# Fewer shared-expert groups among the routed experts, and one piece at every expert

## The chip, the cores and the metric

The kernel runs on one core of one Trainium2 chip. The metric is device time in microseconds (us) from the start of the program to its end on that core. Three runs of the kernel before gave 2823.65, 2825.2 and 2827.7 us, a median of 2825.2 us. The profile is of one execution.

## The reference, cut to what matters

The input is `x`, 2 x 2048 tokens of 256 numbers, in float32. Four layers follow one another, each added to `x`: an attention, a mixture of experts, a state-space layer, and the same mixture of experts again with the same weights. The change touches the mixture alone, and so acts twice in a run.

```python
logits = x @ router_w.T;  probs = softmax(logits)
topk_w, topk_ids = top_k(probs, 8)              # 8 of 64 experts for each token
x_buf = zeros((E * C + 1, 256)).at[idx].set(x[tok])      # C = 128 places an expert
g = einsum('ecd,edf->ecf', xb, w_gate);  u = einsum('ecd,edf->ecf', xb, w_up)
y = einsum('ecf,efd->ecd', silu(g) * u, w_down)          # f = 192
routed = segment_sum(y[safe] * weight, tok)
gu = x @ ws_gate_up                              # the shared expert: every token
shared = (silu(gu[:, :192]) * gu[:, 192:]) @ ws_down
return routed + shared
```

## The kernel before, in words

A mixture layer (`ffn`, L1751) has three parts. `phase_route` normalises the tokens, picks eight experts for each and loads the weights of the first 14 routed experts. `phase_experts` (L1320) does the expert products. `phase_merge` (second mixture only) adds the routed sums to `x` and stores it; after the first mixture the state-space layer begins with that addition. Below, "first mixture" has tiles named f1e_ and "second mixture" f2e_.

`phase_experts` has two kinds of work. The shared expert goes over all 4096 tokens, in N = 8 groups of 512. The routed experts are 64 steps, one for each expert, with up to 128 tokens each.

It begins with a stage that this text calls the opening. VectorE (DVE) searches for the first 128 tokens of each expert in 16 index searches (L1535) and turns the result into a list of token numbers, `ids`, with a transpose on TensorE on the way (L1659). During the search TensorE does the first AHEAD = 4 shared groups: for each, four products of 512 columns by two halves (L1622) and the down products (L1612). ScalarE (ACT) applies SiLU or copies (L1490), GpSimd (POOL) multiplies (L1438) and adds to `x` (L1429). On TensorE's queue the transpose for `ids` stands behind the down products of the first half of the last of these groups.

Then come the 64 experts. For expert n:

- POOL gathers the rows of the tokens of expert n + 7 with an indirect DMA (L1445), once expert n - 1 has been weighed, and then scatters the result of expert n - 1 with an indirect DMA that adds into one of two sums in memory (L1453). The scatter waits until the result is weighed and until the scatter two before it has landed. These two issues are all that POOL does there.
- TensorE transposes the gathered rows of expert n + 1 (L1671), makes the gate and up products of expert n (L1695), then a piece of the shared expert if there is one at n, then the down product of expert n - 1 (L1679).
- ACT copies the transposed rows (L1515) and applies SiLU (L1525, L1526). DVE multiplies (L1589, L1591) and weighs (L1560). DVE has a ring of six results, so weighing expert n waits for the landing of the scatter of expert n - 6.
- SyncE (SP) loads the weights of expert n + 14 once the down product of expert n is done, in four DMAs (L1020, L1022, L1023).

The shared groups that the opening leaves, AMONG = N - AHEAD of them, are cut into PIECES = 6 pieces each: gate and up product of one half of the columns (pieces 0 and 1), of the other half (2 and 3), the down product of the first half of the tokens (4) and of the second (5). Pieces 0 to 3 are four matmul records of 512 columns (L1643), pieces 4 and 5 eight records of 256 columns (L1651). ACT has a SiLU at pieces 0 and 2 (L1508), DVE a product at pieces 1 and 3 (L1574) and an addition to `x` at pieces 4 and 5 (L1580). `piece_at(n)` (L1400) tells which piece stands at expert n: with FIRST = 1 and APART = 2 the 24 pieces stand at experts 1, 3, 5, ... 47, and experts 48 to 63 have none. All engines use the same function.

Of the kernel before, what the change touches and what calls it, by code (L numbers as in the profile page):

```python
# [1319 lines left out]
def phase_experts(nc, tag, x_sb, ident, order, xnT_all, table, sums, expert_weights):  # L1320
# [10 lines left out]
    HT = TILES // 2  # L1331


    AHEAD = 4
    AMONG = N - AHEAD
    PIECES = 2 * FC + 2
    FIRST, APART = 1, 2
    with ExitStack() as ctx:
        m = Mem(nc, ctx, tag)
        where = m.sb("where", [P, CAP], U32)  # L1340
# [58 lines left out]

        def piece_at(n):  # L1400

            i, off = divmod(n - FIRST, APART)
            return divmod(i, PIECES) if off == 0 and 0 <= i < AMONG * PIECES else None

        @block.sync
        def _(sp):
# [8 lines left out]
        def _(pool):  # L1415
# [8 lines left out]
            def shared_add(n):  # L1424

                for h in range(2):
                    pool.wait_ge(s_y_ready, v(n * 2 + (h + 1)))
                    rows = x_sb[:, bass.ds(v(n * 2) + HT * h, 2), :]
                    pool.tensor_tensor(rows, rows, s_y[:, h, :].rearrange("p (t d) -> p t d", t=2), ALU.add)\  # L1429
                        .then_inc(s_added, 1)  # L1430

            def shared(n, s, turn, ahead):
                for c in range(FC):
                    pool.wait_ge(s_out, v(n * 4 + (c + 3)))
                    if not early(n, 2):

                        pool.wait_ge(s_down, v(n * 2 - 2))
                    pool.tensor_tensor(s_hh[:, s, c, :], s_gu[:, s, c, :], s_gu[:, s, FC + c, :], ALU.mult)\  # L1438
                        .then_inc(s_hh_ready, 1)
                if not early(n, 1):  # L1440
                    shared_add(n - 1)
            def gather(n):
                if n >= XR:
                    pool.wait_ge(y_ready, n - XR + 1)
                pool.indirect_dma_start(out=xg[n % XR][:, :], out_offset=None, in_=table[:, :],  # L1445
                                        in_offset=bass.IndirectOffsetOnAxis(ap=ids[:, n:n + 1], axis=0))\
                    .then_inc(x_in[n % XR], 16)

            def scatter(n):
                pool.wait_ge(y_ready, n + 1)  # L1450
                if n >= 2:
                    pool.wait_ge(summed[n % 2], 16 * (n // 2))
                pool.indirect_dma_start(out=sums[n % 2][:, :],  # L1453
                                        out_offset=bass.IndirectOffsetOnAxis(ap=ids[:, n:n + 1], axis=0),
                                        in_=y[n % R][:, :], in_offset=None, compute_op=ALU.add)\
                    .then_inc(summed[n % 2], 16)

            for n in range(AHEAD):
                shared(n, n % 2, n // 2, AHEAD - 1 - n)
            pool.wait_ge(ids_ready, 1)  # L1460
            for n in range(LEAD):
                gather(n)
            shared_add(AHEAD - 1)
            for n in range(EXPERTS):
# [5 lines left out]
            scatter(EXPERTS - 1)  # L1470
            pool.wait_ge(s_added, 2 * AHEAD)
            for q in range(2):
# [3 lines left out]
        def _(act):  # L1476
            def shared_y(n, h):
                act.wait_ge(s_down, v(n * 2 + (h + 1)))
                if not early(n, 1):

                    act.wait_ge(s_added, v(n * 2 + (h - 1)))
                act.activation(s_y[:, h, :], pY[:, h, :], ACT.Copy).then_inc(s_y_ready, 1)

            def shared(n, s, turn, ahead):
                for f in range(2 * FC):
                    act.wait_ge(s_gated, v(n * 4 + (f + 1)))
                    if not early(n, 2):

                        act.wait_ge(s_hh_ready, v(n * 2 - 2))
                    act.activation(s_gu[:, s, f, :], s_bank[f], ACT.Silu if f < FC else ACT.Copy).then_inc(s_out, 1)  # L1490
                    if f % 2 and not early(n, 1):
                        shared_y(n - 1, f // 2)
            for n in range(AHEAD):
                shared(n, n % 2, n // 2, AHEAD - 1 - n)
# [23 lines left out]
            for n in range(EXPERTS):  # L1518
                if n + 1 < EXPERTS:
                    copy_x(n + 1)  # L1520
                act.wait_ge(gated, n + 1)
                if n >= 2:
                    act.wait_ge(hh_ready, 2 * (n - 1))

                act.activation(sg[H:P, n % 2, 0:2 * CAP], pG[0:H, n % 2, 0:2 * CAP], ACT.Silu).then_inc(silu_ready, 1)  # L1525
                act.activation(sg[0:H, n % 2, 2 * CAP:3 * CAP], pG[H:P, n % 2, 0:CAP], ACT.Silu).then_inc(silu_ready, 1)  # L1526
                if piece_at(n):
                    piece(*piece_at(n))

        @block.vector  # L1530
        def _(dve):
# [52 lines left out]
            for n in range(EXPERTS):  # L1584
                q = n % 2
                dve.wait_ge(silu_ready, 2 * n + 2)
                if n >= 2:
                    dve.wait_ge(down, n - 1)
                dve.tensor_tensor(hh[0:H, q, :, :].rearrange("p c n -> p (c n)"), sg[H:P, q, 0:2 * CAP],  # L1589
                                  pG[H:P, q, CAP:3 * CAP], ALU.mult).then_inc(hh_ready, 1)  # L1590
                dve.tensor_tensor(hh[H:P, q, 0, :], sg[0:H, q, 2 * CAP:3 * CAP], pG[0:H, q, 2 * CAP:3 * CAP],  # L1591
                                  ALU.mult).then_inc(hh_ready, 1)
                if piece_at(n):
                    piece(*piece_at(n))
                if n >= 1:
                    weigh(n - 1)
# [154 lines left out]
def ffn(nc, io, tag, x_sb, ident, table, sums, out):  # L1751
    with ExitStack() as ctx:
        m = Mem(nc, ctx, tag)
        order = m.sb("order", [P, TOK // 2 + CAP])
        xnT_all = m.sb("xnT_all", [P, DC, TOK])
        expert_weights = ExpertWeights(m, io)
        phase_route(nc, io, tag + "r", x_sb, ident, table, order, xnT_all, expert_weights)
        phase_experts(nc, tag + "e", x_sb, ident, order, xnT_all, table, sums, expert_weights)
    if out is not None:
        phase_merge(nc, tag + "m", x_sb, sums, out)  # L1760
# [669 lines left out]
```

## Time and profile before

| what | value |
|---|---|
| median of three runs | 2825.2 us |
| profiled execution, its own time | 2823.65 us |
| its span | 2821.7 us |
| TensorE busy (PE) | 2386.1 us, 85% |
| VectorE busy (DVE) | 2258.6 us, 80% |
| ScalarE busy (ACT) | 1691.3 us, 60% |
| GpSimd busy (POOL) | 961.9 us, 34% |

The shares are means over stages with different limits: attention takes about the first half, the first mixture lies around 1596 to 1857 us of the span, the state-space layer follows, and the second mixture lies around 2514 to 2775 us. What the change does is to be read inside the two mixtures. In the rows below, PEclk is the TensorE clock that was granted, as a share of 2.4 GHz (0.5 is 1.2 GHz), and the DMA share is how busy the 16 DMA engines were, which can pass 1 where transfers overlap. A matmul in float32 stands in the trace as two records.

### The profile page before, as it was taken

The numbers are of one execution on the slowest core, as the hardware profiler recorded it, in microseconds if no ns is written. First come the engines' busy times: TensorE is split into PE (matmuls) and PEld (weight loads), VectorE is DVE, ScalarE is ACT, GpSimd is POOL, SyncE is SP. The second block draws the span as 40 slices with busy tenths as digits, with TensorE's granted clock in tenths as the row PEclk, the third lists the DMA queues.
The fourth block names the chain that finished last, engine by engine and source line by source line (L and its number), as shares of the span: only waits on it lengthen the run. The fifth ranks groups of instructions, "written<-read, shape, count | busy, mean of one in ns | idle before, by whom it ended". The sixth has DMA issues, their size and how long they took to land. (4 is left out here: it accounts for less than half of the span.)

```text
span 2821.7 us, 45555 instructions
## 1 busy us (share of the span) xinstructions
PE 2386.1 (85%) x14814; PEld 1060.6 (38%) x14814; DVE 2258.6 (80%) x3705; ACT 1691.3 (60%) x3462; POOL 961.9 (34%) x729
## 2 busy tenths in 40 slices
PE   8898999999999999999986799917476676679991
PEld 5322222222222222222225478812122222357881
DVE  7898999999999999999924844428799999785443
ACT  3347888888888888888881433306556556443330
POOL 4500000000000000000020277772499999426772
PEclk9879999999999999999997799957799999879996
DMA  4505111111111111111145469981234333245997
GB/s 152 145 24 177 43 34 50 50 36 40 50 50 36 40 50 50 32 44 50 28 132 186 142 162 270 234 124 28 55 112 113 105 112 110 85 142 153 272 239 204
DMA packets 255163, 293.69 MB, mean 104 GB/s; under 512 B 39120, under 2 KB 210448, under 8 KB 254928
## 3 DMA queue, kind: packets, MB, share of 16 engines
q1 hardware_dynamic: 213664, 235.09, 28.7%
q0 software_dynamic: 33104, 46.42, 8.9%
q10 hardware_dynamic: 8160, 9.32, 1.0%
q8 instruction: 115, 1.88, 0.3%
q14 instruction: 120, 0.98, 0.1%
HBM read 223.35 MB, written 66.75 MB: 103 GB/s over the span
## 5 line engine op out<-in xcount | busy, mean ns | idle before, releaser
L746 DVE TENSOR_REDUCE att_mx<-att_pR 128x1 f32<-128x512 f32 x2048 | 1266.2, 683 | 32.7 <-PE att_pR L786 32.7
L729 ACT ACTIVATE att_probs<-att_pS 128x512 f32<-128x512 f32 x2048 | 1064.0, 603 | 230.1 <-PE att_pS L816 229.9
L833 PE MATMUL att_pA<-att_probs,att_vh 128*17 128x512 f32 x4096 | 539.1, 598 | 12.6 <-ACT att_acc_sb L710 12.2
L816 PE MATMUL att_pS<-att_q,att_k 64*128 64x512 bf16 x1344 | 458.4, 379 | 0.6 <-DMA att_q<-att_nmT 0.4
L2299 PE MATMUL sc_pY<-sc_hc,all_ident 128*128 128x512 f32 x512 | 261.1, 634 | 126.9 <-DVE sc_hc L2256 102.8
L2165 POOL TENSOR_TENSOR sc_bh<-ssm_du,sc_b 128x1024 f32<-128x1024 f32 x128 | 297.7, 2358 | 8.9 <-DVE sc_hc L2256 4.7
L673 POOL TENSOR_TENSOR att_neg<-att_mx,att_minus 128x16 f32<-128x16 f32 x32 | 7.1, 221 | 842.4 <-DVE att_mx L754 842.4
L786 PE MATMUL att_pR<-head_k,head_q 64*128 64x512 bf16 x704 | 257.7, 403 | 14.3 <-PEq L72 7.4
L816 PE MATMUL att_pS<-head_q,head_k 64*128 64x512 bf16 (+1 forms) x1408 | 263.6, 380 | 0.2
L816 PE MATMUL att_pS<-att_qs,att_ks 64*128 64x512 bf16 x1344 | 260.6, 377 | 0.3
L786 PE MATMUL att_pR<-att_ks,att_qs 64*128 64x512 bf16 x672 | 259.3, 386 | 0.0
L786 PE MATMUL att_pR<-att_k,att_q 64*128 64x512 bf16 x672 | 258.9, 385 | 0.4 <-DVE att_mx L746 0.4
L2246 DVE TENSOR_TENSOR_SCAN sc_bh<-sc_pD,sc_carry,sc_bh 128x1024 f32<-128x1024 f32 x96 | 222.3, 2341 | 1.7 <-ACT sc_bh L2212 1.7
L2299 PEld LDWEIGHTS sc_pY<-sc_hc,all_ident 128*128 128x128 f32 x512 | 91.8, 196 | 276.7 <-DVE sc_hc L2256 140.6
L786 PEld LDWEIGHTS att_pR<-att_ks,att_qs 64*128 64x128 bf16 x672 | 62.3, 93 | 334.7 <-DVE att_mx L746 311.5
L816 PEld LDWEIGHTS att_pS<-att_q,att_k 64*128 64x128 bf16 x1344 | 124.0, 93 | 89.4 <-ACT att_probs L729 15.8
L786 PEld LDWEIGHTS att_pR<-head_k,head_q 64*128 64x128 bf16 x704 | 66.3, 94 | 235.7 <-DVE att_mx L746 209.2
L666 POOL COPY att_vh<-all_v 128x256 f32<-128x256 f32 x32 | 12.6, 397 | 414.0 <-PE att_pA L833 414.0
L833 PEld LDWEIGHTS att_pA<-att_probs,att_vh 128*17 128x17 f32 x4096 | 69.0, 95 | 141.5 <-issue 76.9
L1453 POOL DMA_INDIRECT expert_sum<-f2e_y,f2e_ids x64 | 101.4, 1584 | 28.3 <-issue 13.2
L1453 POOL DMA_INDIRECT expert_sum<-f1e_y,f1e_ids x64 | 101.4, 1584 | 26.0 <-issue 18.4
L816 PEld LDWEIGHTS att_pS<-head_q,head_k 64*128 64x128 bf16 (+1 forms) x1408 | 85.4, 94 | 62.1 <-ACT att_probs L729 7.2
(320 smaller groups left out, 3595.7 us busy)
## 6 DMA issues: line engine op xcount, KB each, us to landing
sc_b<-scan_rows SPq DMA_DIRECT2D x128, 256.0 KB
f_wgu<-in_w_gate SPq DMA_DIRECT2D x128, 192.0 KB
f_wgu<-in_w_up SPq DMA_DIRECT2D x128, 192.0 KB
expert_sum<-att_zeros SPq DMA_DIRECT2D x4, 4224.0 KB, 21.2
f_wd<-in_w_down SPq DMA_DIRECT2D x128, 128.0 KB
sc_c<-scan_rows SPq DMA_DIRECT2D x40, 256.0 KB
head_q<-query_parts SPq DMA_DIRECT2D x132, 64.0 KB, 2.2
head_k<-key_parts SPq DMA_DIRECT2D x132, 64.0 KB, 2.2
```

What stands on the lines that cost most here:

```text
L666: pool.tensor_copy(vh[s][:, :, 0:DK], src.rearrange("p n t d -> p (n t) d")).then_inc(v_in, 1)
L673: pool.tensor_tensor(neg[:, :], mx[:, :], minus[:, :], ALU.mult).then_inc(neg_ready, 1)
L729: act.activation(probs[:, k % (2 * HALF), :], bank(place(k)), ACT.Exp, scale=float(DK) ** -0.5).then_inc(expd, 1)
L746: dve.tensor_reduce(mx4[s][:, k // QC, k % QC:k % QC + 1], pR[:, (s + k) % 3, :], AX.X, ALU.max).then_inc(maxed, 1)
L786: pe.matmul(pR[:, (s + k) % 3, :], q[rows, t * P:(t + 1) * P], kk[rows, c * GROUP:(c + 1) * GROUP], start=True, stop=True).then_inc(row_sc ...
L816: mm = pe.matmul(bank(place(k)), kk[rows, t * P:(t + 1) * P], q[rows, c * GROUP:(c + 1) * GROUP], start=not half, stop=bool(half))
L833: mm = pe.matmul(pA[32 * c:32 * c + DK + 1, :], vh[s][:, t, :], probs[:, (HALF * g + j) % (2 * HALF), :], start=(t == 0), stop=(t == KT - ...
L1453: pool.indirect_dma_start(out=sums[n % 2][:, :], out_offset=bass.IndirectOffsetOnAxis(ap=ids[:, n:n + 1], axis=0), in_=y[n % R][:, :], in_ ...
L2165: pool.tensor_tensor(bh[k % H_RING][:, :, :], du[:, :, col(b, k)], b_sb[s][:, :].rearrange("p (a n) -> p a n", a=1).to_broadcast([P, DC, S ...
L2246: dve.tensor_tensor_scan(both, pD[:, k % D_RING, :, :].rearrange("p c n -> p (c n)"), both, 0.0 if k < STATES else carry[:, 0, n:n + 1], A ...
L2299: mm = pe.matmul(pY[:, c, :], ident[:, :], hc[hc_slot(k)][:, c, :], start=(n == 0), stop=(n == STATES - 1))
```

## The change

Two constants and the function that places the pieces are changed. AHEAD goes from 4 to 5, so that the opening does five shared groups and the stage among the experts three. Pieces stand at every expert from 1 on instead of at every second one: 18 pieces at experts 1 to 18, and none at 19 to 63.

```diff
-    AHEAD = 4
+    AHEAD = 5
     AMONG = N - AHEAD
     PIECES = 2 * FC + 2
-    FIRST, APART = 1, 2
+    FIRST = 1
...
         def piece_at(n):
 
-            i, off = divmod(n - FIRST, APART)
-            return divmod(i, PIECES) if off == 0 and 0 <= i < AMONG * PIECES else None
+            i = n - FIRST
+            return divmod(i, PIECES) if 0 <= i < AMONG * PIECES else None
```

On TensorE, in the opening of the first mixture, this is the difference (L1622 are gate and up products, L1612 down products of the shared expert, L1659 the transpose for `ids`):

```order
 L1612 MATMUL f1e_pY<-f_s_wd,f1e_s_hh 128x256 x4
 L1622 MATMUL f1e_pG<-f_xnT_all,f_s_wgu 96x512 x4
+L1612 MATMUL f1e_pY<-f_s_wd,f1e_s_hh 128x256 x4
+L1622 MATMUL f1e_pX<-f_xnT_all,f_s_wgu 96x512 x4
+L1612 MATMUL f1e_pY<-f_s_wd,f1e_s_hh 128x256 x4
+L1622 MATMUL f1e_pG<-f_xnT_all,f_s_wgu 96x512 x4
 L1612 MATMUL f1e_pY<-f_s_wd,f1e_s_hh 128x256 x8
 L1659 MATMUL f1e_pI<-all_ident,f1e_slots 128x64
```

A whole group of 8 gate and up products and 8 down products now stands ahead of the transpose.

On POOL, at the same place, L1438 are the products and L1429 the additions of the shared expert, L1445 the first seven gathers:

```order
 L1438 TENSOR_TENSOR f1e_s_hh<-f1e_s_gu 96x512 x2
 L1429 TENSOR_TENSOR all_x<-all_x,f1e_s_y 128x512 x2
+L1438 TENSOR_TENSOR f1e_s_hh<-f1e_s_gu 96x512 x2
+L1429 TENSOR_TENSOR all_x<-all_x,f1e_s_y 128x512 x2
 L1445 DMA f1e_xg<-token_table,f1e_ids 128x320 x7
 L1429 TENSOR_TENSOR all_x<-all_x,f1e_s_y 128x512 x2
```

Two products and two additions come ahead of the gathers. Behind them the gathers and scatters of the 64 experts stand on POOL as they stood.

On TensorE among the experts, this is the first difference (L1695 gate and up products of an expert, L1643 a piece, L1679 the down product, L1671 the transposes of the next expert's rows):

```order
 L1671 MATMUL f1e_pX<-all_ident,f1e_xg 128x128 x2
 L1695 MATMUL f1e_pG<-f1e_xT,f_wgu 128x128 x6
-L1679 MATMUL f1e_pY<-f_wd,f1e_hh 128x256 x2
-L1671 MATMUL f1e_pX<-all_ident,f1e_xg 128x128 x2
-L1695 MATMUL f1e_pG<-f1e_xT,f_wgu 128x128 x6
 L1643 MATMUL f1e_pI<-f_xnT_all,f_s_wgu 96x512 x2
 L1679 MATMUL f1e_pY<-f_wd,f1e_hh 128x256 x2
 L1671 MATMUL f1e_pX<-all_ident,f1e_xg 128x128 x2
 L1695 MATMUL f1e_pG<-f1e_xT,f_wgu 128x128 x6
```

The expert without a piece that stood between two pieces is gone from there; it stands behind the last piece.

## Rows read from the trace of the kernel before

**Rows 1.** Stretches: engines' busy us (instructions), granted clock, DMA share, GB/s.

```profile
1656.00:1806.00 150.00, 150.00 (x946) 128.30 (x945) 65.48 (x154) 51.09 (x143) 117.49 (x92) 1.00 1.04 270
1806.00:1840.00 34.00, 33.75 (x250) 32.02 (x249) 16.44 (x42) 14.25 (x42) 26.05 (x21) 1.00 0.73 161
2100.00:2150.00 50.00, 33.21 (x75) 12.10 (x75) 50.00 (x31) 32.26 (x81) 48.95 (x22) 1.00 0.44 112
```

**Rows 2.** Timeline, TensorE, experts 0 to 4: start, us, what [idle before].

```profile
1646.33 2.64 PE L1695 MATMUL f1e_pG<-f1e_xT,f_wgu 128*128 128x128 f32 x12
1648.76 0.63 PE L1671 MATMUL f1e_pX<-all_ident,f1e_xg 128*128 128x128 f32 x2
...
1653.66 1.50 PE L1695 MATMUL f1e_pG<-f1e_xT,f_wgu 128*128 128x128 f32 x12
...
1656.10 1.50 PE L1695 MATMUL f1e_pG<-f1e_xT,f_wgu 128*128 128x128 f32 x12
1657.43 1.88 PE L1643 MATMUL f1e_pI<-f_xnT_all,f_s_wgu 128*96 128x512 f32 x4
...
1660.25 1.50 PE L1695 MATMUL f1e_pG<-f1e_xT,f_wgu 128*128 128x128 f32 x12
```

**Rows 3.** Timeline, POOL, end of the first mixture's experts.

```profile
1810.30 1.59 POOL L1453 DMA_INDIRECT expert_sum<-f1e_y,f1e_ids  x1 [0.30 <-issue]
1812.19 0.99 POOL L1445 DMA_INDIRECT f1e_xg<-token_table,f1e_ids  x1 [0.31 <-issue]
1813.65 1.59 POOL L1453 DMA_INDIRECT expert_sum<-f1e_y,f1e_ids  x1 [0.46 <-DVE f1e_y L1560]
...
1817.24 1.59 POOL L1453 DMA_INDIRECT expert_sum<-f1e_y,f1e_ids  x1 [0.71 <-DMA expert_sum<-f1e_y,f1e_ids]
...
1821.71 1.59 POOL L1453 DMA_INDIRECT expert_sum<-f1e_y,f1e_ids  x1 [1.59 <-DMA expert_sum<-f1e_y,f1e_ids]
...
1834.47 1.59 POOL L1453 DMA_INDIRECT expert_sum<-f1e_y,f1e_ids  x1 [0.30 <-issue]
1836.36 0.99 POOL L1445 DMA_INDIRECT f1e_xg<-token_table,f1e_ids  x1 [0.30 <-issue]
1837.65 1.59 POOL L1453 DMA_INDIRECT expert_sum<-f1e_y,f1e_ids  x1 [0.30 <-issue]
...
1855.84 1.55 POOL L1453 DMA_INDIRECT expert_sum<-f1e_y,f1e_ids  x1 [1.08 <-DMA expert_sum<-f1e_y,f1e_ids]
```

**Rows 4.** Timeline, DVE, the last weighing of the first mixture.

```profile
1846.12 0.48 DVE L1560 TENSOR_SCALAR f1e_y<-f1e_pY,f1e_xg 128x256 f32<-128x256 f32 x1 [0.76 <-PE f1e_pY L1679]
```

**Rows 5.** Timeline, TensorE, the opening of the first mixture.

```profile
1616.48 3.60 PE L1622 MATMUL f1e_pX<-f_xnT_all,f_s_wgu 128*96 128x512 f32 x8
...
1626.81 3.60 PE L1622 MATMUL f1e_pX<-f_xnT_all,f_s_wgu 128*96 128x512 f32 x8
...
1637.73 1.99 PE L1612 MATMUL f1e_pY<-f_s_wd,f1e_s_hh 96*128 96x256 f32 x8 [0.43 <-POOL f1e_s_hh L1438]
1640.33 0.28 PE L1659 MATMUL f1e_pI<-all_ident,f1e_slots 64*128 64x64 f32 x1 [0.60 <-DVE f1e_slotf L1547]
```

**Rows 6.** Timeline, POOL: first gather and first scatter, first mixture.

```profile
1641.61 1.10 POOL L1445 DMA_INDIRECT f1e_xg<-token_table,f1e_ids  x1 [1.48 <-DVE f1e_ids L1553]
...
1655.64 1.65 POOL L1453 DMA_INDIRECT expert_sum<-f1e_y,f1e_ids  x1 [0.30 <-issue]
```

**Rows 7.** Timeline, DVE, the product of a piece.

```profile
1659.41 0.68 DVE L1574 TENSOR_TENSOR f1e_s_hh<-f1e_s_gu,f1e_pI 96x512 f32<-96x512 f32 x1 [0.33 <-issue]
```

**Rows 8.** Timeline, POOL, second mixture: scatters 0, 8, 47 and 55.

```profile
2574.13 1.64 POOL L1453 DMA_INDIRECT expert_sum<-f2e_y,f2e_ids  x1 [0.30 <-issue]
...
2602.56 1.59 POOL L1453 DMA_INDIRECT expert_sum<-f2e_y,f2e_ids  x1 [1.24 <-DVE f2e_y L1560]
...
2729.83 1.59 POOL L1453 DMA_INDIRECT expert_sum<-f2e_y,f2e_ids  x1 [0.30 <-DVE f2e_y L1560]
...
2755.33 1.59 POOL L1453 DMA_INDIRECT expert_sum<-f2e_y,f2e_ids  x1 [0.30 <-issue]
```

**Rows 9.** Timeline, SyncE's queue, two loads of one expert's weights, start of each.

```profile
1798.46 0.55 SPq L1020 DMA_DIRECT2D f_wgu<-in_w_gate  x1
...
1800.89 0.60 SPq L1020 DMA_DIRECT2D f_wgu<-in_w_gate  x1
```

## The prediction, on record before the changed kernel ran

> **What bounds the kernel now.** I began with the page's busy shares, which cannot decide here since they mix stages, and went on to busy time by stretch. Among the experts TensorE is busy in every one of 150 us, at the full clock, and POOL in 117.49; the DMA share is 1.04 at 270 GB/s [rows 1]. That makes TensorE look like the bound. The timeline tells more. Where TensorE has no piece, an expert takes it 2.44 us (from 1653.66 to 1656.10), with a piece 4.15 us (from 1656.10 to 1660.25), so a piece costs 1.71 us and a pair of one with and one without 6.59 us, 3.29 an expert [rows 2].
>
> POOL has a pace of its own. Near the end, with nothing to wait for, a scatter follows the last one by 3.18 us (1834.47 to 1837.65): 1.59 for the scatter, 0.99 for the gather and twice 0.30 of issue [rows 3]. So POOL needs 3.18 us an expert and TensorE on average 3.29 while there are pieces. The spacing of the pieces holds the two in balance. After expert 48 TensorE goes at 2.44 and POOL stays at 3.18 or more: the last weighing starts at 1846.12 [rows 4], the last scatter at 1855.84 [rows 3]. The end of the stage is POOL's, nearly 10 us behind the rest. The mixture ends when that scatter has landed, so the sum below follows the scatters.
>
> **The opening.** A shared group takes TensorE 10.33 us there (1616.48 to 1626.81) [rows 5]. The fifth is put ahead of the transpose for `ids`. TensorE sat idle 0.60 us before that transpose, waiting for DVE [rows 5], so the index search covers 0.6 of the 10.33 and no more; the 16 searches had just hidden the four groups. The transpose comes 9.7 us later, and with it the first gather, which waited for `ids` [rows 6]. POOL has two products and two additions more, but they go at TensorE's pace: POOL had been idle 1.48 us before its first gather [rows 6], and with its own work 10.3 us and `ids` 9.7 us later, 0.9 us of that idle time is left. ACT's four activations and two copies are smaller still. Cost: +9.7 us a mixture. The bounds are 9.0 and 10.4: the small waits between engines may shift, and no row makes them larger than one or two of these idle times.
>
> **The experts with pieces.** All 18 pieces now stand in a row. I checked what each waits for. The closest case is piece 4, which needs DVE's product of piece 3, formerly two experts back and now one. DVE makes it right behind TensorE's piece, while TensorE has a down product, two transposes and six more products, 2.44 us, before it reaches piece 4. That hides DVE's product of 0.68 us with the 0.33 ahead of it [rows 7]. ACT's SiLUs have as much room. So each step takes 4.15 us, and POOL, which needs 3.18, waits 0.97 us in each of them. It cannot use the time: it gathers at most seven experts ahead and can scatter only what is weighed. Scatters 0 to 17 therefore span 17 x 4.15 = 70.6 us.
>
> **The experts without pieces.** From expert 19 TensorE could go at 2.44, but POOL still needs 3.18. POOL starts this stretch with no lead, so scatters 17 to 55 take at least 38 x 3.18 = 120.8 us. TensorE runs ahead until the gathers and the ring of six results stop it, around expert 33 by the difference of 0.74 us an expert; from there it waits. Scatters 0 to 55 come to 191.4 us. Before, they took 1837.65 - 1655.64 = 182.0 us in the first mixture [rows 3, 6] and 2755.33 - 2574.13 = 181.2 us in the second [rows 8]. (The last gather is expert 63's and stands ahead of scatter 55.) That is +9.4 and +10.2 us. In words: half of 48 experts used to give POOL 3.29 us; now 18 give it too much and the rest too little. The last eight scatters wait for one another's landing and stay as they are, 18.2 us.
>
> What TensorE sheds, 6 pieces of 1.71 us = 10.3 us, counts for nothing, since TensorE is not last. A later waiter is not needed to see that: its work is already done when POOL ends.
>
> **Waits for landings.** A scatter waits for the one two before it. Once pieces are over and weights are still loading, TensorE's pace of 2.44 lets SP send loads back to back; a load takes SP 2.43 us (1798.46 to 1800.89) [rows 9]. In the first mixture that stretch shows what it does: scatters at 1813.65, 1817.24 and 1821.71 wait up to 1.59 us, and three intervals from 1810.30 average 3.80 us, 0.62 above the pace [rows 3]. In the second mixture scatters 47 to 55 take 25.50 us, 3.19 each, so the same burst costs nothing there, and scatters 8 to 47, where POOL is mostly behind, 127.27 us or 3.26 each, 0.08 above the pace [rows 8]. Loads will now run while about 26 scatters of the free stretch are made. The ends are 26 x 0.0 = 0 and 26 x 0.62 = 16 us a mixture. I take 3 us, near the second mixture's 0.08 (2 us) with a little for the burst, because the 39 intervals are the longer row.
>
> Here a rule bears. The Trainium skill ("DMA: Bandwidth & Descriptors", Queues, rings and completion order) says that a DMA engine takes turns between the queues that have work, a packet at a time. By it a deep queue of weight loads doubles a scatter's wait at worst and does not let it grow with the depth of the queue. The sum by that rule is nearer 3 than 16 us; no row here shows a long flood, so I leave the upper end in.
>
> **The sum.** Twice 9.7 for the openings, 9.4 and 10.2 for POOL's pace, twice 3 for landings: +45.0 us. On the profiled execution's own 2823.65 us that is 2868.7. The median of the runs shown is 1.6 us higher, so I forecast 2870 us. The forecast's own bounds: 2 x 9.0 + 19.6 + 0 = 38 gives 2862 and 2 x 10.4 + 19.6 + 2 x 8 = 56 gives 2881.
>
> **The rivals.**
>
> *TensorE sets the end.* If the stage followed TensorE, each mixture would gain 6 x 1.71 = 10.3 and pay 9.7: -0.6, in all 2824, no change. It decides if POOL can do an expert in 2.44 us or has a lead that lasts. For it speaks TensorE's share of 150 of 150 us [rows 1]. Against it speaks POOL's steady 3.18 us with only the 0.30 of issue between its instructions, and its being last by nearly 10 us [rows 3, 4]. The Trainium skill ("Perfetto Trace Analysis", Identifying the Most-Contended Engine) would have one optimise the engine with the highest occupancy, which by the stretch's row is TensorE. The order of the last instructions speaks the other way. Chance 4%, half of one of them for an actual gain.
>
> *The flood of loads is heavy.* POOL pays 0.62 us on each of 26 scatters: 16 instead of 3 us a mixture, 2870 + 26 = 2896. For it: the three intervals of the first mixture [rows 3]. Against it: the second mixture. Chance 11%.
>
> *The clock falls.* From expert 33 on TensorE waits 0.74 of every 3.18 us. After its wait for the first gather it ran at 1.2 GHz: twelve records of the gate and up products took 2.64 us against 1.50 [rows 2]. All of an expert at that level is about 2 x 2.44 = 4.9 us, above POOL's 3.18. Were half of 30 experts like that, a mixture would lose 15 x 1.7 = 26 us: 2922. Against it: in the state-space layer TensorE is busy 33.21 of 50 us and keeps the full clock [rows 1], and a TensorE that is slower than POOL has no gaps left. The Trainium skill ("TensorE: Matmul & The Clock Gate", A second HAM failure mode: psum-queue depth-cycling) tells of a kernel whose short idle times between groups made the clock go up and down; that is this rival. Chance 3%.
>
> *The fifth group is hidden.* If the index search left room, only 19.6 + 6 remain: 2851. Against it: 0.60 us of idle time, no more [rows 5]. Chance 3%.
>
> **How the numbers follow.** The forecast has 79%. The range from 2857 to 2888 holds nearly all of it and the near part of the heavy flood. A measurement of this kernel can tell about 0.2%, 5.6 us. Slower by more: 79 + 11 + 3 + 3 = 96%, of which I give 1 back for what I have not thought of, 95%. The same: 3%. Faster: 2%.
>
> **What would show it.** In the changed kernel's profile the transpose for `ids` stands 9.7 us later and TensorE has no idle time before it. Products of experts 2 to 19 follow one another by 4.15 us. POOL waits for the weighing in each step up to scatter 17, then its scatters follow by 3.18 to 3.3 us up to scatter 55, and TensorE begins to wait for gathers or for free results around expert 33. The last scatter lies some 22 us later than before, counted from the start of the mixture. I am wrong if POOL's interval drops below 3.18 us, if TensorE shows no waits in the second half, or if DVE or ACT holds a piece up so that a step with a piece takes more than 4.15 us.

## The result, and the profile after

The changed kernel takes 2875.0 us (median of four timed runs, 2873.8 to 2881.4), the kernel before 2826.3 us beside it: a ratio of 1.0177, 95% interval 1.0162 to 1.0192 (the two medians alone give 1.0172). The forecast was 2870 us, with a range of 2857 to 2888. The change makes the kernel 1.8% slower.

The profiled execution took 2875.3 us, that of the kernel before 2823.65. The table sets them side by side, in us.

| stretch | before | after | difference |
|---|---|---|---|
| first mixture, first index search to last scatter | 259.4 | 283.1 | +23.7 |
| second mixture, the same | 258.4 | 284.1 | +25.7 |
| from the one to the other (state-space layer and routing) | 659.3 | 662.9 | +3.6 |
| before the first mixture | 1596.4 | 1595.3 | -1.1 |

The two mixtures make +49.4 us, and the medians differ by 48.7. The +3.6 us between them is no effect of the change: that stretch took 657.5 to 662.9 us in the profiles of the fourteen kernels of this study, in no order.

TensorE in the opening of the first mixture, from the timeline of the changed kernel (start, us, what [idle before]), which answers to [rows 5]:

```profile
1595.32 6.25 PE L1622 MATMUL f1e_pX<-f_xnT_all,f_s_wgu 128*96 128x512 f32 x8 [5.45 <-PEq L72]
...
1625.50 3.60 PE L1622 MATMUL f1e_pX<-f_xnT_all,f_s_wgu 128*96 128x512 f32 x8
...
1635.82 3.60 PE L1622 MATMUL f1e_pX<-f_xnT_all,f_s_wgu 128*96 128x512 f32 x8
...
1646.61 1.99 PE L1612 MATMUL f1e_pY<-f_s_wd,f1e_s_hh 96*128 96x256 f32 x8 [0.29 <-POOL f1e_s_hh L1438]
1648.53 0.28 PE L1659 MATMUL f1e_pI<-all_ident,f1e_slots 64*128 64x64 f32 x1
```

A group still takes 10.32 us, and the idle time ahead of the transpose is gone: by the time TensorE comes to it, DVE's part is ready. The transpose stands 53.2 us after the first product of the opening (1595.32 to 1648.53). Before, it was 43.9 us (1596.45 to 1640.33).

POOL in the same mixture, from its timeline (scatters 0, 1, 17, 18, 29, 55 and 63), which answers to [rows 3, 6]:

```profile
1663.83 1.65 POOL L1453 DMA_INDIRECT expert_sum<-f1e_y,f1e_ids  x1 [0.30 <-issue]
1666.74 1.00 POOL L1445 DMA_INDIRECT f1e_xg<-token_table,f1e_ids  x1 [1.25 <-DVE f1e_y L1560]
1668.04 1.58 POOL L1453 DMA_INDIRECT expert_sum<-f1e_y,f1e_ids  x1 [0.30 <-issue]
...
1734.46 1.59 POOL L1453 DMA_INDIRECT expert_sum<-f1e_y,f1e_ids  x1 [0.30 <-issue]
1736.35 0.99 POOL L1445 DMA_INDIRECT f1e_xg<-token_table,f1e_ids  x1 [0.30 <-issue]
1737.65 1.59 POOL L1453 DMA_INDIRECT expert_sum<-f1e_y,f1e_ids  x1 [0.30 <-issue]
...
1775.64 1.59 POOL L1453 DMA_INDIRECT expert_sum<-f1e_y,f1e_ids  x1 [0.30 <-issue]
...
1860.27 1.59 POOL L1453 DMA_INDIRECT expert_sum<-f1e_y,f1e_ids  x1 [0.30 <-issue]
...
1878.44 1.55 POOL L1453 DMA_INDIRECT expert_sum<-f1e_y,f1e_ids  x1 [1.08 <-DMA expert_sum<-f1e_y,f1e_ids]
```

While there are pieces, POOL sits idle about 1.25 us ahead of each gather, 0.30 of issue and the rest a wait for DVE's weighing. At scatter 17 that stops, and from there 3.18 us separate two scatters where nothing else holds them. Scatters 0 to 17 take 70.6 us, 17 to 55 take 125.8, and the last eight 18.2.

The engines' busy time by stretch in the changed kernel (busy us and instructions of PE, PEld, DVE, ACT, POOL, where PEld are TensorE's weight loads; granted clock, DMA share, GB/s), which answers to [rows 1]:

```profile
1656.00:1733.00 77.00, 77.00 (x432) 61.51 (x431) 30.31 (x68) 23.21 (x63) 49.18 (x39) 0.98 0.85 203
1733.00:1770.00 37.00, 34.39 (x250) 31.93 (x249) 16.63 (x42) 14.11 (x42) 28.08 (x22) 1.00 1.07 299
1770.00:1822.00 52.00, 42.17 (x287) 35.79 (x285) 19.01 (x48) 16.55 (x48) 40.37 (x33) 1.00 1.03 270
```

In the first stretch TensorE is full and POOL busy in 49 of 77 us. In the third POOL is busy in 40 of 52, which with the 0.30 of issue is nearly all it can be, and TensorE has 10 us of gaps. The waits view of 1766 to 1870 says what ended them (us in total, times, longest):

```profile
PE f1e_pX L1671 <- DMA f1e_xg<-token_table,f1e_ids: 16.0, 19, 1.9
```

TensorE waits for gathers that POOL, at its own pace, has not issued early enough. The first such wait, at 1762.83, is in the step of expert 31, for the rows of expert 32.

### The profile page after: what moved, and what is told of

Same layout as the page of the kernel before. It is cut to its first block and busy times, and to the rows that moved or that the text cites. A ratio compares the mean times of both kernels' runs of the same rounds, so it can differ in the third digit from the quotient of the medians.

```text
span 2873.5 us, 45573 instructions
## 1 busy us (share of the span) xinstructions
PE 2403.4 (84%) x14814; PEld 1057.4 (37%) x14814; DVE 2253.8 (78%) x3697; ACT 1695.9 (59%) x3470; POOL 971.8 (34%) x737
## 5 line engine op out<-in xcount | busy, mean ns | idle before, releaser
L1589 DVE TENSOR_TENSOR f2e_hh<-f2e_sg,f2e_pG 64x256 f32<-64x256 f32 x64 | 27.1, 423 | 120.0 <-ACT f2e_sg L1526 120.0
L1589 DVE TENSOR_TENSOR f1e_hh<-f1e_sg,f1e_pG 64x256 f32<-64x256 f32 x64 | 27.1, 423 | 118.9 <-ACT f1e_sg L1526 118.9
```

## The experiments

All were run beside the kernel before. "Pieces" are placed by `piece_at`.

**Only the placing of the pieces.**

```diff
-    FIRST, APART = 1, 2
+    FIRST, APART = 1, 1
```

> Of the change only the placing: four shared groups in the opening, 24 pieces at experts 1 to 24. Theory (POOL's 3.18 us an expert sets the stage, and it loses 0.97 us in each step of 4.15 us that it can't make up): openings as before; scatters 0 to 23 take 23 x 4.15 = 95.5 us, scatters 23 to 55 take 32 x 3.18 = 101.8 us and some 5 us of waits for landings, 202 us against 182; +20 to 21 us a mixture, 2867 us in all. Rival (TensorE's sum of work sets the end, and the order of the pieces is of no weight): 2826 us, as before.

Measured: 2866.9 us, ratio 1.0160 (1.0144 to 1.0175), +43 us. Scatters 0 to 55 took 201.7 and 202.4 us. That is the theory's time. The rival, 2826 us, falls: the order of the pieces alone costs 43 us.

**Only the fifth group.**

```diff
-    AHEAD = 4
+    AHEAD = 5
```

> Of the change only the fifth group: 18 pieces at experts 1, 3, ... 35. Theory: opening +9.3 us a mixture; scatters 0 to 35 at 3.29 us (115.2 us), then 20 x 3.18 = 63.6 us and 1 to 2 us of waits, 180 to 181 us against 182 and 181; +7 to 8.5 us a mixture, about 2842 us. Rival (TensorE's sum): +9.3 - 10.3 = -1 us a mixture, 2824 us.

Measured: 2842.9 us, ratio 1.0075 (1.0059 to 1.0091), +19 us. Scatters 0 to 55 took 181.6 and 182.2 us. The time is the theory's; the rival, 2824 us, falls. The six pieces less give POOL nothing, since the time they free is TensorE's. What POOL waits for DVE's weighing ahead of its gathers tells the two parts apart. First mixture, waits view, the kernel with only the placing changed, then that with only the fifth group (us, times, longest):

```profile
POOL f1e_xg L1445 <- DVE f1e_y L1560: 30.4, 26, 1.3
```

```profile
POOL f1e_xg L1445 <- DVE f1e_y L1560: 4.4, 11, 0.5
```

The two parts alone come to +62 us and together to +49, because with five groups only 18 steps of 4.15 us are left of the 24: six waits of 0.97 us less in each mixture are 11.6 us.

**Five groups, a piece at every third expert.**

```diff
-    AHEAD = 4
+    AHEAD = 5
...
-    FIRST, APART = 1, 2
+    FIRST, APART = 1, 3
```

> Five groups in the opening, 18 pieces at experts 1, 4, ... 52. TensorE's mean with pieces is 2.44 + 1.71 / 3 = 3.01 us, below POOL's 3.18. Theory: POOL sets the pace from the first expert on: 55 x 3.18 = 174.9 us for scatters 0 to 55 and 3 to 4 us of waits, 3 us less than before; with +9.3 of the opening +6 us a mixture, 2838 us. Rival (waits for landings grow when weights load at a higher rate): 182 us or more, 2845 us.

Measured: 2840.9 us, ratio 1.0068 (1.0052 to 1.0083). Scatters 0 to 55 took 180.4 and 179.9 us, between the two theories: POOL sets the pace, but it meets 5 us of waits above its 174.9 and not 3.

**Four groups, two pieces in five experts.** This was meant to beat both kernels.

```diff
-            i, off = divmod(n - FIRST, APART)
-            return divmod(i, PIECES) if off == 0 and 0 <= i < AMONG * PIECES else None
+            at = [FIRST + 5 * i // 2 for i in range(AMONG * PIECES)]
+            return divmod(at.index(n), PIECES) if n in at else None
```

> Four groups in the opening as before, 24 pieces at experts 1, 3, 6, 8, 11, ... 58, two in five. TensorE's mean is 2.44 + 0.4 x 1.71 = 3.12 us. Theory: POOL sets the pace throughout, 174.9 us and 3 to 4 us of waits for scatters 0 to 55, 3 us a mixture less than before: 2820 us. Rival (a POOL that is always behind only meets more waits for landings, as its 3.26 us in the second mixture): within 2 us of before, 2825 us.

Measured: 2826.4 us, ratio 1.0001 (0.9991 to 1.0010). The theory's 3 us a mixture did not come; the rival was right. In the first mixture POOL's scatters wait more for landings than in the kernel before, where the same row reads 5.7 us in 5 times:

```profile
POOL expert_sum L1453 <- DMA expert_sum<-f1e_y,f1e_ids: 8.9, 8, 1.5
```

A POOL that hardly has to wait for TensorE waits for its own scatters instead.

**The changed kernel without later weight loads.**

```diff
-            for n in range(WR, EXPERTS):
+            for n in range(0):
...
-                pe.wait_ge(w_in[w], 64 * (n // WR + 1))
+                pe.wait_ge(w_in[w], 64)
```

> The changed kernel without the loads of the weights of experts 14 to 63, which use what lies in the 14 slots; no other work is left out. Theory (scatters wait for landings because weight loads fill the DMA engines): scatters 17 to 55, 125.8 and 126.8 us in the changed kernel, come down to 38 x 3.18 = 121 us; -5 to -6 us a mixture, 2864 us. Rival (that excess comes from DVE or TensorE handing results over late): no more than 1 us, 2874 us.

Measured: 2861.7 us, ratio 1.0130 (1.0111 to 1.0149), 13 us less than the changed kernel; in the profiled executions 11 of them lie in the two mixtures. POOL's timeline in this kernel, scatters 17 and 55, and what the trace says of its scatters' landing:

```profile
1733.38 1.59 POOL L1453 DMA_INDIRECT expert_sum<-f1e_y,f1e_ids  x1 [0.30 <-issue]
...
1854.52 1.59 POOL L1453 DMA_INDIRECT expert_sum<-f1e_y,f1e_ids  x1 [0.30 <-DVE f1e_y L1560]
```

```profile
DMA to landing us min/median/max: 3.7/3.8/5.6
```

That is 121.1 us for 38 scatters, 3.19 each, in both mixtures. The excess in the changed kernel, 4.7 and 5.7 us over this, comes from the weight loads. The profile puts part of it down to "issue" or to DVE's weighing. Scatter 23 of the changed kernel, for one (1755.80, first mixture), has 1.23 us of idle time that is named after DVE, but its weighing ended at 1748.08. What is left for it to wait for is the landing of scatter 21.

**Half of the scatters, before and after.**

```diff
             def scatter(n):
+                if n % 2:
+                    return
                 pool.wait_ge(y_ready, n + 1)
...
```

DVE's waits for landings, and the wait at the end of the stage, are adapted to the scatters that are left, here and in the next pair.

> The kernel before with the scatters of the odd experts left out, so that POOL needs 2 x 0.99 + 1.59 + 3 x 0.30 = 4.47 us for two experts, 2.24 each. Theory: TensorE's 3.29 us sets the stage, which ends with the last weighing instead of nearly 10 us later: -10 to -13 us a mixture, 2802 us.

> The changed kernel with the scatters of the odd experts left out. Theory (the change costs time only through POOL's pace and the opening, and TensorE's saving is real): against the kernel before with the same scatters left out, +9.3 for the opening and -10.3 for the pieces, -1 us a mixture, so within 4 us of it, 2800 us. Rival (steps with a piece at every expert, or the DMA load, cost by themselves): most of the 49 us stays as a difference between the two.

Measured: 2809.6 us (2804.5 to 2814.5) and 2839.1 us (2836.3 to 2841.8). The difference of 29.5 us fits neither the theory's 4 nor the rival's 49, and the kernel before in this form is 8 us above its theory's 2802. The waits view of the changed kernel in this form, 1740 to 1850 us, shows what holds POOL there:

```profile
POOL expert_sum L1455 <- DMA expert_sum<-f1e_y,f1e_ids: 19.3, 11, 2.7
```

The scatters of even experts all went to one sum, so that each had to wait for the landing of the one just before. In the first mixture those of experts 18 to 46 stood 5.1 to 7.1 us apart, not 4.47. POOL had less work and was still slow. The next pair lets them take the two sums in turn.

```diff
...
+                j = n // 2
...
-                    pool.wait_ge(summed[n % 2], 16 * (n // 2))
-                pool.indirect_dma_start(out=sums[n % 2][:, :],
+                    pool.wait_ge(summed[j % 2], 16 * (j // 2))
+                pool.indirect_dma_start(out=sums[j % 2][:, :],
...
```

> The kernel before without the scatters of the odd experts, and with the rest going to the two sums in turn. (With all of them to one sum, each waited for the landing of the one just before, 5.6 to 6 us a pair of experts, and POOL was not as light as meant.) Theory: TensorE's 3.29 us sets the stage, as in the version with one sum: 2809 us. Rival (the landings held that one too): some us less.

> The changed kernel in the same way. Theory (the 29.5 us between the two versions with one sum came from scatters that wait for each other's landing, 33.6 to 39 us for 12 experts): with two sums POOL needs 4.47 us a pair, TensorE goes at 2.44 us from expert 19 on, and opening and pieces cancel: within 4 us of the kernel before in this form, 2807 us. Rival (weights and gathers at 2.44 us an expert are more than the DMA engines move; 337 GB/s against the 270 to 290 seen): gathers come late and 10 to 20 us stay.

Measured: 2808.3 us (2806.4 to 2808.9) before and 2803.3 us (2801.4 to 2805.2) after. With a light POOL the loss of 49 us is gone. From the first scatter to the last it is now 179.1 us in both mixtures, against 189.4 and 189.5: the 10.3 us that TensorE sheds count in full, and pay for the opening. The 5 us between the medians, 1 more than the theory's 4, are not clearly a saving: the ratios to the kernel before, 0.9947 (0.9930 to 0.9963) and 0.9928 (0.9911 to 0.9944), overlap in their intervals, and in the two profiled executions the mixtures together differ by 1.6 us only. The stretch of the changed kernel's form that answers to the third above:

```profile
1770.00:1822.00 52.00, 52.00 (x389) 49.94 (x388) 25.62 (x65) 21.95 (x64) 38.04 (x32) 1.00 1.10 324
```

TensorE is full again, and the DMA engines move 324 GB/s beside it. The rival, that they could not feed TensorE at 2.44 us an expert, falls for this form with half of the scatters; with all of them it was not tried.

**The same pair without later weight loads.**

> The kernel before with half of its scatters, to two sums in turn, and without the weight loads of experts 14 to 63. Both theories: TensorE sets the end, 2808 us.

> The changed kernel with half of its scatters, to two sums in turn, and without the weight loads of experts 14 to 63. If POOL's pace and the DMA load are all that the change runs into: -1 us a mixture against the kernel before in this form, within 4 us, 2806 us. If steps with a piece at every expert cost TensorE something by themselves: 10 us or more over it.

Measured: 2807.4 us (2805.9 to 2809.2) and 2800.3 us (2799.6 to 2803.6). The changed form is 7 us faster here, where the theory allowed 4 either way, and with ratios (0.9944 and 0.9923) that again overlap in their intervals. It is not 10 us or more slower, so a piece at every expert costs TensorE nothing by itself.

**More gathers ahead.** The changed kernel with

```diff
-    XR = 8
-    LEAD = XR - 1
+    XR = 12
+    LEAD = 7
...
+            gathered = LEAD
...
-                if n + LEAD < EXPERTS:
-                    gather(n + LEAD)
+                lead = min(2 * n // 3, 4)
+                while gathered < min(n + LEAD + lead + 1, EXPERTS):
+                    gather(gathered)
+                    gathered += 1
```

> The changed kernel with 12 buffers for gathered rows in place of 8, and four gathers more made ahead among the first seven experts, in the time that POOL waits there. Theory (what POOL waits among the pieces is lost only because it may not work ahead): four gathers of 1.29 us leave the stretch without pieces, -5.2 us a mixture, 2865 us. Rival (TensorE's or the landings' pace sets the second stretch): 2875 us, no change.

Measured: 2867.1 us, ratio 1.0143 (1.0122 to 1.0165), 8 us less than the changed kernel by the medians and 10 by the ratios. Four gathers fit into POOL's idle time among the pieces: scatters 0 to 17 take 70.8 and 70.7 us, as before them 70.6. By the medians 8 of the 10.4 us of both mixtures come back. The profiled execution has it uneven: scatters 0 to 55 took 195.6 and 192.8 us, 0.9 and 4.6 us less than in the changed kernel. So this part of the time was lost because POOL may not work ahead in it. How much of the rest could be used was not tried.

## Why the prediction was right, and where it was off

*What bounds the stage.* Right. POOL's last scatter stands 9.7 us behind the last weighing in the first mixture of the changed kernel too (1878.44 and 1868.71), and TensorE's saving counted only where POOL was light.

*The opening, +9.7 us.* It was +9.3 in both mixtures, inside the bounds. In the first mixture the opening's first eight records, which start at a granted clock of 0.50 (1.2 GHz), took 6.25 us, before 6.44, and the wait for POOL's product was 0.29 in place of 0.43 us. That is most of the difference.

*The steps with pieces, 17 x 4.15 = 70.6 us.* Measured 70.6 in both. In the timeline of 1680 to 1700 us the products of one expert follow those of the last by 4.15 us (1682.62, 1686.77), with no wait for DVE or ACT between them.

*Waits for landings, 3 us a mixture.* This term was too small. Scatters 17 to 55 took 125.8 and 126.8 us against 121.1 without weight loads: 4.7 and 5.7 us. The prediction took 3 us for some 26 scatters, 0.12 each: the 0.08 of the kernel before's second mixture and a little for the burst. In that second mixture POOL was behind too: from scatter 4 on, each one started 2.6 us or more after its weighing had ended, where about 1.6 is the least. But there one expert's weights were loaded every 3.3 us on average, after 2.4 and 4.2 us in turn. In the changed kernel they come faster as long as TensorE runs at 2.44 us an expert. From SyncE's queue, two experts' loads:

```profile
1742.28 0.60 SPq L1020 DMA_DIRECT2D f_wgu<-in_w_gate  x1
...
1744.79 0.60 SPq L1020 DMA_DIRECT2D f_wgu<-in_w_gate  x1
```

While they do, scatters 17 to 29 took 41.2 us in the first mixture (1734.46 to 1775.64) and 42.1 in the second, 3.43 and 3.50 each, 0.24 and 0.32 above the 3.19 without loads. Then TensorE waits for gathers, loads come every 3.3 to 3.4 us on average, and scatters 29 to 55 follow by 3.26 us in both mixtures, 0.07 above it, as in the row that the prediction leaned on. So what was mis-sized in the term is the burst: it lasts some 12 scatters and costs about 0.3 us each, less than the 0.62 of the rival and more than the 0.12 that was taken. The sign "3.18 to 3.3 us up to scatter 55" was missed in this part. That the rate of the loads makes the difference is read from where the waits lie; the runs show only that without loads they are gone.

With the measured sizes in place the prediction's sum is 2 x 9.3 + 9.4 + 10.2 + 4.7 + 5.7, and 2 x 0.3 for a pace of 3.19 rather than 3.18: +49.2 us, against +49.4 in the two mixtures.

*TensorE's waits.* They began at expert 31 where 33 was said.

*The rivals.* "TensorE sets the end" is true of the kernels with half the scatters to two sums in turn; in the changed kernel POOL sets it. The heavy flood, 16 us a mixture, did not come. By the rule of the Trainium skill ("DMA: Bandwidth & Descriptors", Queues, rings and completion order) that the engines take turns between queues, a scatter's wait stays bounded while many loads are queued. The 4.7 and 5.7 us are in line with that, but no run varied how many loads are queued. That another form of the kernel moved 324 GB/s speaks against a plain lack of bandwidth. The clock did not fall: the granted clock reads 1.00, 2.4 GHz, in the stretch where TensorE was busy 42.17 of 52 us with gaps up to 1.9 us. The fifth group was not hidden.

Open stays how a single scatter's landing is delayed by a weight load. It was not tried to give the scatters four sums in place of two, which might take these waits away in both kernels.

## What to carry to other kernels

An engine that is busy all the time need not be the one that sets the end: look at which engine's last instruction of a stage comes last, and take its own pace where nothing holds it. Where two engines have nearly the same pace (here 3.29 and 3.18 us), work that is spread evenly over one of them keeps the other going, and pushing that work together makes the other wait first and fall behind later. Time gained on one engine counted for nothing here until the other was made lighter. And a wait that is taken from a row of one pace of loads need not hold at another.

## What the runs showed of the hardware

In the changed kernel without later weight loads, where the gathers and scatters go on, an indirect scatter that adds takes POOL 1.59 us to issue and lands 3.7 to 5.6 us after it was issued. With two sums in turn each must land within two of POOL's steps, 6.4 us. So a chain of additions into one tensor can hold an engine that seems only to issue: in the form with one sum, scatters 4.47 us of POOL's work apart came 5.1 to 7.1 us apart.

The 16 DMA engines moved 324 GB/s for 52 us, at a DMA share of 1.10, in the changed kernel with half of its scatters to two sums. That is more than the 270 at which the share already read 1.04 in the kernel before: a share of 1 was not the end of what they could move.
